# Laying 50,000 edges on 128 partitions in place of 125, with 176 filling edges

## The chip, the cores and the metric

The kernel runs on one core of one Trainium2 chip. The metric is the device time of one execution in microseconds. Before the change three runs gave 6500.01, 6503.61 and 6505.77 us, with a median of 6503.61 us.

## The reference, cut to what matters

The reference runs four graph layers over one graph of 50,000 nodes (128 features each) and 50,000 edges. Each layer normalises the rows of `x`, applies a ReLU, and adds the layer's result back to `x`. Every layer has the same core, a weighted sum over edges:

```python
msg = xw[row] * norm[:, None]                       # one row per edge, gathered by its source
out = jax.ops.segment_sum(msg, col, num_segments=N) # summed by its destination
```

The edge list comes in as `src`, `dst`, `edge_type_4` and two weight vectors, each of 50,000 elements; `dst` is sorted. One layer sums along the reversed edges as well, and one scales its edge weights by the least and the greatest of them.

## The kernel before, in words

Nodes are padded from 50,000 to `NPAD` = 49 * 1024 = 50,176 and worked in `NG` = 49 groups of 1024 (8 blocks of 128). Each group owns 9 tiles of 128 edge slots: one for each block, and one for what overflows. A table `meta` in device memory holds a record of 8 words for each slot, once for the forward and once for the reversed edges. The later stages read a record's source node, fetch that row with an indirect DMA on GpSimd, and sum the rows by TensorE with one-hot matrices.

The stage that the change touches is `place_edges` (L184). It is the first stage, and decides for each edge which slot it gets. The edges lie in SBUF as `EP` = 125 partitions by `ET` = 400 columns, so one column is 125 edges and partition p holds 400 consecutive edges. Eight columns (`UN`) are a chunk, so there are `CH` = 50 chunks.

- SyncE (L244 to L255) loads five edge vectors, one DMA each, on the semaphore `s_load`. Then it loads the layers' weights (30 DMAs, L248), and, when GpSimd has written the tile `empty`, fills the two tables with empty records (L251).
- VectorE first waits for all five loads (L301), then computes keys and the 8-word payloads `pay` on whole 125x400 tiles (L304 to L346). After that it works column by column. `hots` (L358) writes four one-hot tiles, `hot` (L365) and `hotc` (L367), for the next column, and a multiply-and-sum (L418) reads the column's ranks out of PSUM. `begin` (L371) and `finish` (L391) end a chunk: `finish(i - 1)` runs in the middle of chunk i and writes the slot numbers `idx` of chunk i - 1 (L409).
- TensorE does eleven matmuls of 392 columns for each column of edges (ranks before and after, a histogram, six for the weight sums), and at the ends of a chunk 32 more on `p_over`. Its weights `before`, `after` and `ones` are 125x125 tiles.
- ScalarE scales the one-hot tiles by the weights (L456).
- GpSimd (L257 to L287) waits for `idx` of a chunk and then issues 16 indirect DMAs, each of which scatters one column's 125 records of 32 bytes into one of the two tables (L282). There are 2 * 400 of them. After the last it waits until all have landed, and the next stage begins behind that.

`idx` has a place of its own for every chunk, so VectorE never waits for GpSimd's scatters through a semaphore. The constants `EP` and `ET` (L29) are used by name everywhere in the stage, and in `place_late` (L526 on), whose work runs only when a group's overflow exceeds its ninth tile.

Of the kernel before, what the change touches and what calls it, by code (L numbers as in the profile page):

```python
# [6 lines left out]
I32 = mybir.dt.int32  # L7
# [4 lines left out]
NODES, EDGES, D, TYPES = 50000, 50000, 128, 4  # L12
P = 128
J = 8
GN = P * J
NG = -(-NODES // GN)
NPAD = NG * GN
# [4 lines left out]
LAST_P = (NODES - (NG - 1) * GN) // J  # L22
# [3 lines left out]
ROUNDS = 1 + -(-(EDGES - 2 * P) // P)  # L26
R_EXTRA = NG * CAP
SLOTS = R_EXTRA + (ROUNDS - 1) * NG * P
EP, ET = 125, 400  # L29
MW = 8  # L30
W_NODE, W_TYPED, W_COL, W_EW, W_PLAIN = range(5)
EPS = 1e-5
UN = 8
CH = ET // UN
NS = 2
OVER = float(1 << 23)
assert NG % 2 == 1 and EP * ET == EDGES and ET % UN == 0 and R_EXTRA % P == 0 and SLOTS < 1 << 23 and LAST_P * J + (NG - 1) * GN == NODES


class Scope:  # L40
# [5 lines left out]
    def sb(self, name, shape, dt):  # L46
        return self.nc.alloc_sbuf_tensor(f"{self.prefix}_{name}", shape, dt)
# [4 lines left out]
    def sem(self, name):  # L52
        return self.nc.alloc_semaphore(f"{self.prefix}_{name}")
# [130 lines left out]
def place_edges(nc, m, w, src, dst, etype, w_in, w_out):  # L184

    with nc.cleanup_on_exit():
        sb, sem = nc.alloc_sbuf_tensor, nc.alloc_semaphore
        ps = nc.alloc_psum_tensor
        names = ("fwd", "rev")
        ends = {"fwd": sb("dst_sb", [EP, ET], I32), "rev": sb("src_sb", [EP, ET], I32)}  # L190
        et = sb("type_sb", [EP, ET], I32)
        ws = {"fwd": sb("w_in_sb", [EP, ET], F32), "rev": sb("w_out_sb", [EP, ET], F32)}
        ew = sb("ew_sb", [EP, ET], F32)
        ti, tj, tk = (sb(f"tmp_{n}", [EP, ET], I32) for n in "ijk")
        tf, tb = sb("tmp_f", [EP, ET], F32), sb("tmp_b", [EP, ET], BF16)
        key = sb("key", [EP, ET, 2 * NS], F32)
# [29 lines left out]
        ph, pt = ps("p_hist", [P, 512], F32), ps("p_t", [P, 512], F32)  # L226

        s_load, s_weights, s_c, s_zero, s_empty, s_filled = (sem(f"e_{n}") for n in ("load", "weights", "const", "zero", "empty", "filled"))
        s_dve, s_hot, s_hotw, s_rest = (sem(f"e_{n}") for n in ("dve", "hot", "hotw", "rest"))
        s_rank, s_ranked = [sem(f"e_rank{i}") for i in range(NS)], [sem(f"e_ranked{i}") for i in range(NS)]  # L230
        s_begin, s_hotg, s_over, s_pick, s_post = (sem(f"e_{n}") for n in ("begin", "hotg", "over", "pick", "post"))
        s_end, s_idx, s_pay, s_ready, s_order, s_near = (sem(f"e_{n}") for n in ("end", "idx", "pay", "ready", "order", "near"))
        s_sent = [[sem(f"e_sent{i}_{u}") for u in range(UN)] for i in range(NS)]
        s_mt, s_mr, s_mb, s_deg, s_inv, s_root = (sem(f"e_{n}") for n in ("mt", "mr", "mb", "deg", "inv", "root"))
        BEGIN, END = 6, 10

        def many(ap):
            return ap[:, :].rearrange("p (c u) -> p c u", u=UN)
# [4 lines left out]
        with nc.Block() as block:  # L243
            @block.sync  # L244
            def _(sp):
                for t, a in ((ends["fwd"], dst), (ends["rev"], src), (et, etype), (ws["fwd"], w_in), (ws["rev"], w_out)):
                    sp.dma_start(t[:, :], a.rearrange("(p t) -> p t", t=ET)).then_inc(s_load, 16)
                for t, a in w.loads:  # L248
                    sp.dma_start(t if isinstance(t, bass.AP) else t[:, :], a).then_inc(s_weights, 16)
                sp.wait_ge(s_empty, 4)  # L250
                for s in names:  # L251
                    sp.dma_start(m.meta[s][0:R_EXTRA, :].rearrange("(p a) w -> p (a w)", p=P),
                                 empty[:, :, :].rearrange("p a w -> p (a w)")).then_inc(s_filled, 16)
                sp.wait_ge(s_load, 16 * 5)
                sp.wait_ge(s_weights, 16 * len(w.loads))  # L255

            @block.gpsimd  # L257
            def _(pool):
                pool.memset(before[:, :], 1.0).then_inc(s_zero, 1)
                pool.memset(after[:, :], 1.0).then_inc(s_zero, 1)  # L260
                pool.wait_ge(s_zero, 2)
                pool.affine_select(out=before[:, :], in_=before[:, :], compare_op=ALU.is_gt, fill=0.0,
                                   base=0, pattern=[[1, EP]], channel_multiplier=-1).then_inc(s_c, 1)
                pool.affine_select(out=after[:, :], in_=after[:, :], compare_op=ALU.is_ge, fill=0.0,
                                   base=0, pattern=[[-1, EP]], channel_multiplier=1).then_inc(s_c, 1)
                pool.iota(empty[:, :, 0], [[0, R_EXTRA // P]], base=0, channel_multiplier=1).then_inc(s_empty, 1)
                pool.iota(empty[:, :, 1], [[0, R_EXTRA // P]], base=0,
                          channel_multiplier=TYPES).then_inc(s_empty, 1)
                pool.memset(empty[:, :, 2:3].bitcast(F32), -1.0).then_inc(s_empty, 1)
                pool.memset(empty[:, :, 3:MW], 0).then_inc(s_empty, 1)  # L270
                pool.iota(steps[:, :], [[P, ROUNDS - 1]], base=P, channel_multiplier=0,
                          allow_small_or_imprecise_dtypes=True).then_inc(s_c, 1)
                pool.iota(aside[:, :], [[1, CH * NS * UN]], base=R_EXTRA, channel_multiplier=CH * NS * UN,
                          allow_small_or_imprecise_dtypes=True).then_inc(s_c, 1)
                pool.wait_ge(s_filled, 32)
                pool.wait_ge(s_pay, 1)
                for c in range(CH):
                    pool.wait_ge(s_idx, c + 1)
                    for u in range(UN):
                        for i, s in enumerate(names):  # L280
                            at = (c * NS + i) * UN + u
                            pool.indirect_dma_start(  # L282
                                m.meta[s][:, :], bass.IndirectOffsetOnAxis(ap=idx[:, at:at + 1], axis=0),
                                pay[s][:, c * UN + u, :], None).then_inc(s_sent[i][u], 16)
                for i in range(NS):
                    for u in range(UN):
                        pool.wait_ge(s_sent[i][u], CH * 16)  # L287

            @block.vector
            def _(dve):  # L290
# [7 lines left out]
                link(dve.scalar_tensor_tensor(out=raw[:, 0:NB], in0=m.iota[0:EP, 0:NB], scalar=256.0, in1=fold[:, 0:NB],  # L298
                                              op0=ALU.is_ge, op1=ALU.mult)).wait()
                link(dve.tensor_tensor(code[:, :], m.iota[0:EP, 0:NB], raw[:, 0:NB], ALU.add))  # L300
                dve.wait_ge(s_load, 16 * 5)  # L301
                link.wait()

                link(dve.reduce_max(wm[:, 0:1], ws["fwd"][:, :], AXX))  # L304
# [1587 lines left out]
def program(nc, p, out):  # L1892
    m, w = Mem(nc), Weights(nc, p)
    constants(nc, m)
    place_edges(nc, m, w, p["src"], p["dst"], p["edge_type_4"], p["edge_weight"], p["edge_weight_n2"])
    gates = Gates(nc, m, w)
    dense_in(nc, m, w, gates, p["x"])
    gcn_first(nc, m, w)
    rgcn_first(nc, m, w)
    rgcn_second(nc, m, w)  # L1900
    gate_out(nc, m, gates)
    gated(nc, m, gates)
    gcn_middle(nc, m, "gcn_2", m.A, m.B, w.W3[0], w.b3[0])
    gcn_middle(nc, m, "gcn_3", m.B, m.A, w.W3[1], w.b3[1])
    gcn_last(nc, m, m.A, w.W3[2], w.b3[2], out)
# [19 lines left out]
```

## Time and profile before

| | us |
|---|---|
| median of three runs | 6503.61 |
| the profiled execution's own time | 6502.3 |
| its span, first to last instruction | 6500.6 |
| GpSimd's first scatter starts | 73.46 |
| GpSimd's last scatter starts | 1297.31 |

The profile is of one execution. All times in its rows are counted from the first instruction of the span. 1.7 us of the execution's own time lie outside the span. The engines are PE (TensorE matmul), PEld (TensorE weight load), DVE (VectorE), ACT (ScalarE), POOL (GpSimd) and SP (SyncE). The duration of a POOL row for an indirect DMA is the time in which GpSimd prepares the transfer, and not the transfer itself; a row of the SP queue is likewise the issue alone.

### The profile page before, as it was taken

How to read it: one execution, taken by the hardware profiler on the slowest of the kernel's cores; microseconds unless marked ns; L12 is line 12 of the kernel's file. 1: busy time of each engine (PE TensorE's matmuls, PEld its weight loads, DVE VectorE, ACT ScalarE, POOL GpSimd, SP SyncE). 2: the span in 40 equal slices, each digit the busy share in tenths (PEclk: the TensorE clock that was granted, in tenths of full speed). 3: DMA queues.
4: the chain of work that ended last, by engine and by line, in shares of the span. 5: the costliest groups of instructions: out<-in, count | busy, mean ns of one | idle time of the engine just before them, and what ended most of it. 6: DMA issues, size and time to landing. Idle time of an engine off the chain costs nothing. (4 is left out here: it accounts for less than half of the span.)

```text
span 6500.6 us, 108672 instructions
## 1 busy us (share of the span) xinstructions
PE 5261.8 (81%) x25729; PEld 3580.9 (55%) x25729; DVE 4175.2 (64%) x15188; ACT 2913.5 (45%) x6519; POOL 4591.4 (71%) x4402
## 2 busy tenths in 40 slices
PE   6888888256899899987777999899867767776776
PEld 4555555155566555544445888566545555554554
DVE  8999999377566444436666999688834333333444
ACT  5666666277577622224443222477722222221000
POOL 4888888733677477757775777577667767776776
PEclk9999999678899999998888999999978777777887
DMA  1000000066799888877885666688844444444565
GB/s 41 3 3 3 3 3 3 4 240 237 269 362 363 321 285 308 311 256 268 281 275 186 230 231 228 238 315 309 292 135 143 141 126 139 145 138 154 181 190 165
DMA packets 355624, 1222.81 MB, mean 188 GB/s; under 512 B 102863, under 2 KB 110433, under 8 KB 329909
## 3 DMA queue, kind: packets, MB, share of 16 engines
q1 hardware_dynamic: 216724, 982.46, 40.8%
q0 software_dynamic: 138784, 239.18, 15.1%
q14 instruction: 88, 0.71, 0.0%
q8 instruction: 28, 0.46, 0.0%
HBM read 597.10 MB, written 623.29 MB: 188 GB/s over the span
## 5 line engine op out<-in xcount | busy, mean ns | idle before, releaser
L731 POOL DMA_INDIRECT gath<-table_a,slots_fwd x1323 | 1293.6, 978 | 494.0 <-issue 359.9
L731 POOL DMA_INDIRECT gath<-typed,slots_fwd x882 | 868.6, 985 | 372.6 <-issue 251.7
L731 POOL DMA_INDIRECT gath<-table_b,slots_fwd x882 | 880.2, 998 | 323.9 <-issue 248.4
L282 POOL DMA_INDIRECT meta_fwd<-pay_fwd,idx x400 | 491.0, 1227 | 183.8 <-issue 182.8
L282 POOL DMA_INDIRECT meta_rev<-pay_rev,idx x400 | 490.6, 1226 | 121.9 <-issue 121.9
L731 POOL DMA_INDIRECT gath<-table_b,slots_rev x441 | 442.0, 1002 | 171.7 <-issue 133.8
L456 ACT ACTIVATE hotw<-hotc,part_fwd 125x128 bf16<-125x128 bf16 x1200 | 393.9, 391 | 341.9 <-DVE hotc L367 340.4
L477 PE MATMUL p_weights<-hot,hotw 125*128 125x392 bf16 x2400 | 466.8, 331 | 17.6 <-ACT hotw L456 2.0
L418 DVE CUSTOM_DVE_ANT_0 junk<-p_rank,hot 125x392 f32<-125x392 f32 x800 | 418.0, 559 | 31.5 <-PE p_rank L477 27.8
L826 PE MATMUL gcn_agg<-gcn_onehot,gath 128*128 128x128 f32 x1568 | 294.1, 313 | 170.3 <-DMA gath<-table_b,slots_fwd 84.7
L1823 ACT ACTIVATE gcn_h<-gcn_hb,dinv 128x128 f32<-128x128 f32 x784 | 239.7, 388 | 365.5 <-DVE gcn_hb L1799 361.4
L456 ACT ACTIVATE hotw<-hotc,part_rev 125x128 bf16<-125x128 bf16 x1200 | 387.8, 386 | 0.0
L826 PE MATMUL gcn_agg<-gcn_onehot_all,gath 128*128 128x512 f32 x392 | 309.3, 934 | 85.4 <-DMA gath<-table_a,slots_fwd 44.5
L1195 PE MATMUL gcn_first_pt<-w_typed,gcn_first_hT 128*128 128x512 f32 x784 | 353.8, 594 | 0.0
L1799 DVE SCALAR_TENSOR_TENSOR gcn_hb<-w_l_b,root_degree,gcn_pn 128x128 f32<-128x128 f32 x784 | 211.3, 343 | 217.9 <-PE gcn_pn L960 217.9
L826 PEld LDWEIGHTS gcn_agg<-gcn_onehot,gath 128*128 128x128 f32 x1568 | 223.8, 202 | 228.2 <-issue 224.2
L763 DVE COPY gcn_val<-slots_fwd 128x9 f32 (+1 forms) x98 | 19.7, 201 | 508.1 <-PE gcn_agg L826 490.6
L477 PEld LDWEIGHTS p_weights<-hot,hotw 125*128 125x128 bf16 x2400 | 214.9, 98 | 238.0 <-ACT hotw L456 107.9
L1195 PE MATMUL rgcn_first_pt<-w_typed,rgcn_first_hT 128*128 128x512 f32 x784 | 344.8, 593 | 0.0
L1814 ACT COPY gcn_aggS<-gcn_agg 128x1024 f32<-128x1024 f32 x98 | 99.3, 1013 | 473.6 <-PE gcn_agg L826 473.6
L960 PEld LDWEIGHTS gcn_pn<-w_l,gcn_aggS 128*128 128x128 f32 x1568 | 241.1, 233 | 85.6 <-issue 85.6
L1888 ACT COPY gcn_last_aggS<-gcn_last_agg 128x1024 f32<-128x1024 f32 x49 | 49.6, 1013 | 531.0 <-PE gcn_last_agg L826 531.0
(326 smaller groups left out, 13034.9 us busy)
## 6 DMA issues: line engine op xcount, KB each, us to landing
typed<-gcn_first_tab SPq DMA_DIRECT2D x49, 2048.0 KB
typed<-rgcn_first_tab SPq DMA_DIRECT2D x49, 2048.0 KB
gate_sums<-gate_out_u SPq DMA_DIRECT2D x49, 1024.0 KB
gated_u<-gate_sums SPq DMA_DIRECT2D x49, 1024.0 KB
table_a<-dense_a SPq DMA_DIRECT2D x49, 512.0 KB, 2.6
x_state<-dense_x SPq DMA_DIRECT2D x49, 512.0 KB, 3.6
gcn_first_xt<-x_state SPq DMA_DIRECT2D x49, 512.0 KB
x_state<-gcn_first_xo SPq DMA_DIRECT2D x49, 512.0 KB
```

The lines of the kernel that those rows point to most:

```text
L282: pool.indirect_dma_start(m.meta[s][:, :], bass.IndirectOffsetOnAxis(ap=idx[:, at:at + 1], axis=0), pay[s][:, c * UN + u, :], None).then_i ...
L418: dve.tensor_tensor_reduce(out=junk[n][:, :], in0=pr[:, n, 0:NB], in1=hot[u % RING][:, n, :], scale=1.0, scalar=0.0, op0=ALU.mult, op1=ALU ...
L456: last = act.activation(hotw[u % RING][:, n, k, :], hotc[u % RING][:, n, :], ACT.Copy, scale=col(part[s][k], i * UN + u))
L477: return pe.matmul(out, w, x, start=False, stop=True, skip_group_check=True)
L731: pool.indirect_dma_start(self.m.gath[par][k][:, :], None, self.table, bass.IndirectOffsetOnAxis(ap=at, axis=0)).then_inc(self.s_gath[par] ...
L826: return pe.matmul(out, w, x, start=False, stop=True, skip_group_check=True)
L960: last = pe.matmul(pn[:, i, :], aT[:, j * P:(j + 1) * P], W[:, :], start=True, stop=True)
L1195: pe.matmul(self.bank(j)[:, :], hT[:, j * P:(j + 1) * P], self.W[:, :], start=True, stop=True).then_inc(self.s_pt, 1)
L1799: last = dve.scalar_tensor_tensor(out=v3(hb[par])[:, j, :], in0=b[:, :], scalar=col(m.root, g * J + j), in1=pn[:, j, :], op0=ALU.mult, op1 ...
L1814: act.copy(aggS[par][:, :], agg[par][:, :]).then_inc(s_ev, 1)
L1823: last = act.activation(h[par][:, j * D:(j + 1) * D], hb[par][:, j * D:(j + 1) * D], ACT.Relu, scale=col(m.dinv2, g * J + j))
L1888: act.copy(aggS[par][:, :], agg[par][:, :]).then_inc(s_ev, 1)
```

## The change

`EP` becomes 128 and `ET` becomes 392, so there are 49 chunks of eight columns. Partitions 0 to 126 hold 392 consecutive edges each; partition 127 holds the last 216 edges and then 176 filling edges. A filling edge goes from a padding node (50,000 to 50,175) to itself; its type and weights are copies of those of the first 176 edges. GpSimd writes the padding nodes' numbers into the tile `pads` with an iota ahead of its other work.

The five loads become fifteen DMAs: five of 127 partitions, five of the 216 last elements, three that fill partition 127 of the type and the weights, and two from `pads` to partition 127 of the two ends, for which SyncE waits.

```diff
-EP, ET = 125, 400
+EP, ET = P, NPAD // P
+LAST_E, PADS = EDGES - (P - 1) * ET, NPAD - EDGES
...
+        pads = sb("pads", [1, PADS], I32)
...
-                    sp.dma_start(t[:, :], a.rearrange("(p t) -> p t", t=ET)).then_inc(s_load, 16)
+                    sp.dma_start(t[0:P - 1, :], a[0:(P - 1) * ET].rearrange("(p t) -> p t", t=ET)).then_inc(s_load, 16)
+                    sp.dma_start(t[P - 1:P, 0:LAST_E], a[(P - 1) * ET:EDGES].rearrange("(p t) -> p t", p=1)).then_inc(s_load, 16)
+                for t, a in ((et, etype), (ws["fwd"], w_in), (ws["rev"], w_out)):
+                    sp.dma_start(t[P - 1:P, LAST_E:], a[0:PADS].rearrange("(p t) -> p t", p=1)).then_inc(s_load, 16)
+                sp.wait_ge(s_pads, 1)
+                for s in names:
+                    sp.dma_start(ends[s][P - 1:P, LAST_E:], pads[:, :]).then_inc(s_load, 16)
...
+                pool.iota(pads[:, :], [[1, PADS]], base=EDGES, channel_multiplier=0).then_inc(s_pads, 1)
...
-                dve.wait_ge(s_load, 16 * 5)
+                dve.wait_ge(s_load, 16 * LOADS)
```

`LOADS` is 15. SyncE's own wait at the end of its block becomes `16 * LOADS` too. Nothing else of the stage is edited; its tiles and loops follow `EP`, `ET` and `CH`.

## Rows read from the trace of the kernel before

**Rows 1.** The page's first part: busy time, share and instructions of each engine.
```profile
PE 5261.8 (81%) x25729; PEld 3580.9 (55%) x25729; DVE 4175.2 (64%) x15188; ACT 2913.5 (45%) x6519; POOL 4591.4 (71%) x4402
```
**Rows 2.** Windows: stretch, its length, busy us by engine, PE clock, DMA share, GB/s.
```profile
600.00:800.00 200.00, 169.17 (x1045) 107.36 (x1046) 182.17 (x723) 138.66 (x422) 160.39 (x131) 1.00 0.09 3
...
1250.00:1300.00 50.00, 0.00 (x0) 0.00 (x0) 0.00 (x0) 0.00 (x0) 38.74 (x33) 0.50 0.09 4
```
**Rows 3.** Groups by line and shape, 0 to 1400 us: busy us, mean ns | idle before.
```profile
L282 POOL DMA_INDIRECT meta_fwd<-pay_fwd,idx x400 | 491.0, 1227 | 183.8 <-issue 182.8 <-DVE idx L409 0.9
...
L477 PEld LDWEIGHTS p_weights<-hot,hotw 125*128 125x128 bf16 x2400 | 214.9, 98 | 238.0 <-ACT hotw L456 107.9 <-issue 0.7
...
L477 PEld LDWEIGHTS p_rank<-hot,before 125*125 125x125 bf16 x800 | 105.8, 137 | 18.8 <-issue 4.5
```
**Rows 4.** Timeline, DVE's slot numbers and POOL's scatters: start us, duration us, what.
```profile
72.18 0.17 DVE L409 CAST idx<-c_slot 125x16 f32 x1 [0.22 <-DVE c_slot L406]
...
73.46 1.36 POOL L282 DMA_INDIRECT meta_fwd<-pay_fwd,idx  x1 [62.16 <-issue]
...
1178.85 0.30 DVE L409 CAST idx<-c_slot 125x16 int32<-125x16 f32 x1
...
1193.96 0.17 DVE L409 CAST idx<-c_slot 125x16 int32<-125x16 f32 x1 [0.15 <-DVE c_slot L406]
...
1297.31 1.19 POOL L282 DMA_INDIRECT meta_rev<-pay_rev,idx  x1 [0.30 <-issue]
```
**Rows 5.** Timeline of POOL in a later stage: gathers of 128 rows, back to back.
```profile
5600.04 0.94 POOL L731 DMA_INDIRECT gath<-table_b,slots_fwd  x1 [0.30 <-issue]
5601.29 0.94 POOL L731 DMA_INDIRECT gath<-table_b,slots_fwd  x1 [0.30 <-issue]
```
**Rows 6.** Groups by line and shape on POOL, whole span: the dearest gathers' mean.
```profile
L731 POOL DMA_INDIRECT gath<-table_b,slots_fwd x882 | 880.2, 998 | 323.9 <-issue 248.4 <-PEq L819 35.7 <-PEq L951 20.1
```
**Rows 7.** DMA view, 100 to 1180 us: packets, bytes; issues by line.
```profile
DMA packets 22492, 3.68 MB, mean 3 GB/s; under 512 B 18972, under 2 KB 22486, under 8 KB 22486
...
q0 software_dynamic: 22486, 3.63, 8.5%
...
meta_rev<-pay_rev,idx POOLq DMA_INDIRECT x352, 2.6
```
**Rows 8.** Timeline: the first of the five loads' issues, and DVE's first work behind them.
```profile
4.40 0.37 SPq L247 DMA_DIRECT2D dst_sb<-in_dst  x1
...
15.33 0.57 DVE L304 TENSOR_REDUCE w_mm<-w_in_sb 125x1 f32<-125x400 f32 x1 [2.16 <-DMA w_out_sb<-in_edge_weight_n]
```
**Rows 9.** Windows: edge loads (125 partitions), table fill (128), the last store (106).
```profile
7.00:8.50 1.50, 0.00 (x0) 0.00 (x0) 1.41 (x1) 0.00 (x0) 1.50 (x3) 1.00 0.33 125
...
25.00:30.00 5.00, 0.00 (x0) 0.00 (x0) 4.79 (x13) 0.00 (x0) 0.00 (x0) 1.00 0.97 412
...
6494.00:6496.00 2.00, 0.00 (x0) 0.00 (x0) 0.00 (x0) 0.00 (x0) 0.00 (x0) 0.50 0.13 53
```
**Rows 10.** Timeline inside one column: a scatter, and a pair of `hotc` that meets it.
```profile
604.16 1.19 POOL L282 DMA_INDIRECT meta_fwd<-pay_fwd,idx  x1 [0.30 <-issue]
...
604.64 0.70 DVE L367 TENSOR_SCALAR hotc<-iota_code,key_near 125x128 bf16<-125x128 bf16 x2
```
**Rows 11.** Groups by line and shape on DVE, 100 to 1150 us (scatters running).
```profile
L365 DVE TENSOR_SCALAR hot<-iota_code,key_near 125x392 bf16<-125x392 bf16 x729 | 250.5, 384 | 16.7 <-DVE key_near L353 16.7
```
**Rows 12.** The same, 38 to 73 us (before the first scatter).
```profile
L365 DVE TENSOR_SCALAR hot<-iota_code,key_near 125x392 bf16<-125x392 bf16 x26 | 7.2, 318 | 0.5 <-DVE key_near L353 0.3
```
**Rows 13.** Timeline of DVE before the first scatter: four columns, chunk's end, four columns, `finish`.
```profile
50.09 0.55 DVE L365 TENSOR_SCALAR hot<-iota_code,key_near 125x392 bf16<-125x392 bf16 x2
...
57.63 0.08 DVE L418 DVE_READ_ACCUMULATOR2_ANT rank<- 125x1 f32 x1
...
72.33 0.55 DVE L365 TENSOR_SCALAR hot<-iota_code,key_near 125x392 bf16<-125x392 bf16 x2
```
**Rows 14.** Waits of DVE, 100 to 1170 us: us in total, times, longest.
```profile
DVE junk L418 <- PE p_rank L477: 22.1, 49, 0.6
```

More of the change, by code:

```diff
@@ L36 @@
 OVER = float(1 << 23)
-assert NG % 2 == 1 and EP * ET == EDGES and ET % UN == 0 and R_EXTRA % P == 0 and SLOTS < 1 << 23 and LAST_P * J + (NG - 1) * GN == NODES
+assert NG % 2 == 1 and NODES == EDGES and LAST_E + PADS == ET and ET % UN == 0 and R_EXTRA % P == 0 and SLOTS < 1 << 23 and LAST_P * J + (NG - 1) * GN == NODES
 class Scope:
@@ L228, in place_edges @@
         s_load, s_weights, s_c, s_zero, s_empty, s_filled = (sem(f"e_{n}") for n in ("load", "weights", "const", "zero", "empty", "filled"))
+        s_pads = sem("e_pads")
         s_dve, s_hot, s_hotw, s_rest = (sem(f"e_{n}") for n in ("dve", "hot", "hotw", "rest"))
@@ L234, in place_edges @@
         s_mt, s_mr, s_mb, s_deg, s_inv, s_root = (sem(f"e_{n}") for n in ("mt", "mr", "mb", "deg", "inv", "root"))
-        BEGIN, END = 6, 10
+        BEGIN, END, LOADS = 6, 10, 15
         def many(ap):
@@ L253, in _ @@
                                  empty[:, :, :].rearrange("p a w -> p (a w)")).then_inc(s_filled, 16)
-                sp.wait_ge(s_load, 16 * 5)
+                sp.wait_ge(s_load, 16 * LOADS)
                 sp.wait_ge(s_weights, 16 * len(w.loads))
```

## The prediction

> **What bounds the kernel now.** I read the busy shares first. They name TensorE (81%) and then GpSimd (71%) [rows 1], but that is a mean over stages, and the change edits only the first, so the windows of that stage come next. Between 600 and 800 us DVE is busy for 182 of 200 us and POOL for 160. Between 1250 and 1300 us every engine stands still but POOL [rows 2]. The timeline shows why: DVE writes its last slot numbers at 1193.96, while POOL's last scatter starts at 1297.31 and ends at 1298.5 [rows 4]. The next stage waits for that.
>
> POOL's 800 scatters run from 73.46 to 1297.31, which is 1223.85 / 799 = 1.532 us each: 1.227 busy, and 0.30 that the profile calls issue. For slot numbers POOL waited 0.9 us in all [rows 3]. A chunk of 16 costs POOL 24.5 us. DVE delivers one every (1178.85 - 72.18) / 48 = 23.06 us [rows 4]. So POOL is the bound by a little and DVE is close behind. Whatever POOL gains per scatter counts only until DVE is the bound.
>
> **The change, part by part.** Sums are made against the profiled execution, 6502.3 us, which is 1.3 below the median.
>
> *Sixteen scatters fewer.* At today's price that is 16 * 1.532 = 24.5 us on POOL. Where DVE is the bound it is one chunk of DVE's, about 23 us.
>
> *The price of a scatter of 128 records.* No row shows one. In the DMA view 704 scatters (352 into each table) made 22486 packets. Of all packets, 22492 less 18972 were of 512 bytes or more, and six of those belong to another queue. That leaves 3514, or five for a scatter [rows 7]. A scatter carries 125 * 32 = 4000 bytes, so five packets hold 25 records each: the transfer is cut over five DMA engines. A count of 128 can be cut over 16 with eight on each. The nearest row is a gather, prepared by the same engine for 128 rows: 0.94 us and 0.30 of issue, back to back at 1.25 [rows 5], 0.998 in the mean of the dearest group [rows 6]. The other end is today's 1.227 grown by 128/125, 1.256. I take the gather's, 0.99 + 0.30 = 1.29, because count and cut are the same there, and only direction and record size differ. A chunk then costs POOL 16 * 1.29 = 20.6 us, under DVE's 23.06. DVE becomes the bound.
>
> *DVE's chunk.* Its instructions cost by columns, not partitions, so 23.06 would stay but for one thing. A `hotc` pair that began at 604.64, inside a scatter from 604.16 to 605.35, took 0.70 us and ended with the scatter [rows 10]. `hot` costs 384 ns in the mean while scatters run and 318 ns before the first [rows 11, 12]: 66 ns * 16 = 1.06 us of a chunk. So DVE is held by the later part of a scatter. Without scatters, four columns take 57.63 - 50.09 = 7.54 us, and a chunk's end, four more columns and `finish` 72.33 - 57.63 = 14.70: a chunk of 22.24 us [rows 13]. If a scatter is 0.25 us shorter, what it loses is most likely of the part that holds DVE. I take half the relief, 22.6 us, between 22.2 and 23.06. The Trainium skill ("SBUF — State Buffer", "A bandwidth-pool intuition that's wrong (but worth ruling out)") says that GpSimd and VectorE in a two-port operation block each other, and its case is GpSimd waiting for VectorE. By that direction alone DVE gains nothing and the time is that of the third rival; the row above shows VectorE waiting as well.
>
> *TensorE.* With 128 weight columns in place of 125, the loads of `before`, `after` and `ones` may cost 98 ns and not 137, as those of 128 columns do [rows 3]. DVE waited for the ranks 22.1 us in 46 chunks [rows 14], so the gain is between 0 and 22 us. I take 0, because a chunk's matmul columns stay.
>
> *The loads.* This part costs. Five loads of 125 partitions show a DMA share of 0.33 at 125 GB/s: 5.3 of 16 engines, 23.7 GB/s each. A transfer of 128 partitions shows 0.97, one of 106 shows 0.13, two engines at about 25 GB/s each [rows 9]. The counts fit the greatest divisor of the partition number up to 16: five for 125, sixteen for 128, two for 106. 127 is prime, so each of the new main loads goes through one engine, and all five through the same one if, as I assume, the choice starts at the same place each time. Today an engine carries 5 * 25 * 1600 = 200,000 bytes; then 5 * 127 * 1568 = 995,680. The 795,680 more take 33.6 us at 23.7 GB/s, or 31.2 at 25.5. DVE waits for them, as it does today until 15.33 [rows 8]. Its set-up up to the first column, some 23 us, shrinks by 2%, 0.4 us. I take a shift of DVE's start by 33 us, between 30 and 38. The Trainium skill ("DMA: Bandwidth & Descriptors", "Why a DMA increments its semaphore by 16 and not by 1") names 127 partitions as one engine, and speaks against this edit as the rows do; it also notes uneven cuts over all 16 engines for some copies of GpSimd's own queue, which would be the second rival if SyncE's queue made them.
>
> *The rest costs nothing.* SyncE issues ten more DMAs at about 0.4 us [rows 8]. Behind them and behind the wait for `pads` stand 30 weight loads, first needed after 1300 us, and the two table fills. Part of these queues behind the loads on the one engine and lands some 40 us later than today, but POOL then waits for slot numbers until about 105. That cover is worth 62 us today [rows 4]; without it, each us of fill would delay POOL by one. The iota, under 0.5 us, lies in the same wait. The filling edges take empty slots of the last group, so later stages issue the same gathers.
>
> **The sum.** First slot numbers: 72.18 + 33 = 105.2. The last but one chunk: 105.2 + 47 * 22.6 = 1167.4. POOL then has 32 scatters left (the last chunk's numbers come 15 us later, inside the first 16): 32 * 1.29 = 41.3, end at 1208.7. Today's end is 1298.5, so 90 us are saved: 6502.3 - 90 = 6412 us. Its own range is 6386 to 6425 (chunk 22.1 to 22.8, start 30 to 38).
>
> **The rivals.**
> *Scatters keep their price (slower).* Then POOL stays the bound and pays for the late start: 106.5 + 783 * 1.532 + 1.2 = 1307, 8.7 us later than today, 6511. If the busy part grows with the records, a scatter costs 1.56, the end is 1330, and the time 6534. It decides from 1.521 us a scatter upward: (1298.5 - 107.7) / 783. For it speaks that scatters are dearer than gathers today and nothing shows direction apart from count; against it the five packets.
> *The loads spread.* If 127 partitions go over many engines, DVE starts about 2 us earlier than today (it waited 2.16 [rows 8]): 6412 - 33 - 2 = 6377. Against it stands the 106-partition store.
> *DVE is held as long as before.* Chunk 23.06: 47 * 0.46 = 22 us more, 6434. For it: the collisions depend on phase, and a shorter scatter starts more often while POOL is behind.
> *A price between.* Up to 1.41 us POOL still keeps up with DVE's 22.6. At 1.48 POOL is the bound: 107.7 + 783 * 1.48 = 1266.5, 32 us saved, 6470.
>
> **How the numbers follow.** My forecast has 0.50, DVE held as before (6425 to 6445) 0.20, the spread loads 0.12, the old price 0.13, the price between 0.05. The range 6374 to 6448 takes in the first three, 0.82. All signs but the old price's are faster. Of its 0.13, half ends near 6511 and half near 6534; 0.2%, about what a measurement of this kernel can tell, is 13 us, so 6511 counts as the same. That gives faster 0.87, same 0.06, slower 0.07.
>
> **What would show it.** After the change the scatters' row should say 392 for each table with a mean near 0.98 us; a mean above 1.2 is the first rival. POOL's idle time put down to `idx` should grow from 0.9 to some 90 us. DVE's first reduction should start near 48 us, with a DMA share near 0.06 up to there; a start before 20 is the second rival. `hot` should fall to about 350 ns, and the distance of slot numbers to 22.6 us. The last scatter should end near 1209. The prediction is wrong if that end does not move, or if later stages change.

## The result, and the profile after

The changed kernel takes 6420.7 us (median of 6 runs, 6411.12 to 6429.94); the kernel before took 6503.04 us on the same chip (6 runs, 6493.27 to 6505.85). The ratio is 0.9875, with a 95% interval of 0.9863 to 0.9888. The forecast was 6412 us, between 6374 and 6448. The profiled execution of the changed kernel took 6412.55 us, with a span of 6410.8.

The page's first part, after, answers to [rows 1]. TensorE and DVE lost 1% of their busy time, about 42 and 45 us; POOL lost 197.

```profile
PE 5220.1 (81%) x25609; PEld 3477.3 (54%) x25609; DVE 4130.4 (64%) x15105; ACT 2898.5 (45%) x6470; POOL 4394.4 (69%) x4387
```

Groups by line and shape of the first stage, after (busy us, mean ns | idle before, and what ended it); the first two answer to the scatters of [rows 3]. A scatter takes 0.964 us (into the other table 1.025) where it took 1.227. POOL's idle time put down to `idx` grew from 0.9 us to 191.9; 95.1 of them are the wait before the first scatter, which before the change stood under issue with 62.16 [rows 4]. The weight loads of the tile `before` fell from 137 ns to 98.

```profile
L292 POOL DMA_INDIRECT meta_rev<-pay_rev,idx x392 | 401.9, 1025 | 119.6 <-issue 119.6
...
L292 POOL DMA_INDIRECT meta_fwd<-pay_fwd,idx x392 | 378.0, 964 | 296.8 <-DVE idx L419 191.9 <-issue 104.9
...
L487 PEld LDWEIGHTS p_rank<-hot,before 128*128 128x128 bf16 x784 | 73.1, 98 | 40.2 <-issue 4.8
```

The DMA view, after, 135 to 1150 us, answers to [rows 7]. No scatter has a packet of 512 bytes or more any longer, and there are 22998 / 719 = 32 packets for a scatter as before; sixteen shares of eight records hold 8 * 32 = 256 bytes each. From issue to landing a scatter takes 2.1 us in place of 2.6. The bytes tell one thing more. Before, 3.63 MB for 704 scatters were 5156 bytes each, where the records are 4000; after, 2.99 MB / 719 are 4159, where the records are 4096. The traces keep each packet's size: a scatter had five packets of 800 bytes, eleven of 100 and sixteen of 4 before, and has sixteen of 256 and sixteen of 4 after.

```profile
DMA packets 23003, 3.03 MB, mean 3 GB/s; under 512 B 22998, under 2 KB 22998, under 8 KB 22998
...
q0 software_dynamic: 22998, 2.99, 2.7%
...
meta_rev<-pay_rev,idx POOLq DMA_INDIRECT x360, 2.1
```

The timeline of the start, after, answers to [rows 8] (start us, duration us, what, the idle time before and what ended it), with a window of its DMA share. SyncE's second issue of a one-row load, which follows the second main load, lasts 7.8 us, and the tables' fill is issued at 56. The DMA engines are 7% busy at 24 GB/s, about the share of one engine of sixteen. DVE starts at 48.45 where it started at 15.33.

```profile
4.40 0.34 SPq L250 DMA_DIRECT2D dst_sb<-in_dst  x1
...
7.54 7.84 SPq L251 DMA_DIRECT2D src_sb<-in_src  x1
...
48.45 0.56 DVE L314 TENSOR_REDUCE w_mm<-w_in_sb 128x1 f32<-128x392 f32 x1 [35.41 <-DMA src_sb<-pads]
...
56.00 0.43 SPq L261 DMA_DIRECT2D meta_fwd<-empty  x1
```
```profile
20.00:30.00 10.00, 0.00 (x0) 0.00 (x0) 0.00 (x0) 0.00 (x0) 0.00 (x0) 1.00 0.07 24
```

The slot numbers and scatters, after, answer to [rows 4]: first the first ones, then the last chunk but one, the last chunk, and the last scatter.

```profile
105.52 0.17 DVE L419 CAST idx<-c_slot 128x16 f32 x1 [0.22 <-DVE c_slot L416]
...
106.67 1.15 POOL L292 DMA_INDIRECT meta_fwd<-pay_fwd,idx  x1 [95.14 <-DVE idx L419]
...
1166.84 0.17 DVE L419 CAST idx<-c_slot 128x16 int32<-128x16 f32 x1
...
1182.32 0.35 DVE L419 CAST idx<-c_slot 128x16 int32<-128x16 f32 x1 [0.15 <-DVE c_slot L416]
...
1206.99 0.96 POOL L292 DMA_INDIRECT meta_rev<-pay_rev,idx  x1 [0.31 <-issue]
```

POOL now waits for DVE at the start of a chunk. A chunk takes DVE (1166.84 - 105.52) / 47 = 22.58 us where it took 23.06. The last scatter ends at 1207.95, 90.55 us earlier than before.

The next rows are groups of DVE, after, 135 to 1150 us. `hot` answers to [rows 11]; below it stand `hotc` and `late`, one of the short instructions of `finish`, and then these two in the kernel before, 100 to 1150 us.

```profile
L375 DVE TENSOR_SCALAR hot<-iota_code,key_near 128x392 bf16<-128x392 bf16 x718 | 241.7, 377 | 16.3 <-DVE key_near L363 16.3
...
L377 DVE TENSOR_SCALAR hotc<-iota_code,key_near 128x128 bf16<-128x128 bf16 x718 | 149.4, 249 | 0.0
...
L408 DVE COPY late<-c_sum 128x16 f32 x45 | 7.9, 175 | 11.2 <-DVE c_sum L406 11.2
```
```profile
L367 DVE TENSOR_SCALAR hotc<-iota_code,key_near 125x128 bf16<-125x128 bf16 x728 | 167.6, 286 | 0.0
...
L398 DVE COPY late<-c_sum 125x16 f32 x45 | 25.3, 562 | 11.2 <-DVE c_sum L396 11.2
```

### The profile page after: what moved, and what is told of

The parts are those of the page before. It is cut to its first block and busy times, and to the rows that moved or that the text cites. A ratio compares the mean times of both kernels' runs of the same rounds, so it can differ in the third digit from the quotient of the medians.

```text
span 6410.8 us, 108184 instructions
## 1 busy us (share of the span) xinstructions
PE 5220.1 (81%) x25609; PEld 3477.3 (54%) x25609; DVE 4130.4 (64%) x15105; ACT 2898.5 (45%) x6470; POOL 4394.4 (69%) x4387
## 5 line engine op out<-in xcount | busy, mean ns | idle before, releaser
L292 POOL DMA_INDIRECT meta_fwd<-pay_fwd,idx x392 | 378.0, 964 | 296.8 <-DVE idx L419 191.9
L466 ACT ACTIVATE hotw<-hotc,part_fwd 128x128 bf16<-128x128 bf16 x1176 | 386.3, 391 | 307.3 <-DVE hotc L377 297.2
L292 POOL DMA_INDIRECT meta_rev<-pay_rev,idx x392 | 401.9, 1025 | 119.6 <-issue 119.6
L487 PE MATMUL p_weights<-hot,hotw 128*128 128x392 bf16 x2352 | 456.9, 330 | 14.4 <-ACT hotw L466 10.5
L428 DVE CUSTOM_DVE_ANT_0 junk<-p_rank,hot 128x392 f32<-128x392 f32 x784 | 409.9, 559 | 32.2 <-PE p_rank L487 31.7
L466 ACT ACTIVATE hotw<-hotc,part_rev 128x128 bf16<-128x128 bf16 x1176 | 380.2, 386 | 0.0
L487 PEld LDWEIGHTS p_weights<-hot,hotw 128*128 128x128 bf16 x2352 | 211.4, 98 | 223.2 <-ACT hotw L466 95.6
```

What stands on the lines that cost most here:

```text
L292: pool.indirect_dma_start(m.meta[s][:, :], bass.IndirectOffsetOnAxis(ap=idx[:, at:at + 1], axis=0), pay[s][:, c * UN + u, :], None).then_i ...
L428: dve.tensor_tensor_reduce(out=junk[n][:, :], in0=pr[:, n, 0:NB], in1=hot[u % RING][:, n, :], scale=1.0, scalar=0.0, op0=ALU.mult, op1=ALU ...
L466: last = act.activation(hotw[u % RING][:, n, k, :], hotc[u % RING][:, n, :], ACT.Copy, scale=col(part[s][k], i * UN + u))
L487: return pe.matmul(out, w, x, start=False, stop=True, skip_group_check=True)
```

## The experiments

My theory A: the number of records of a scatter decides over how many DMA engines it is cut (the greatest divisor up to 16); the fewer records each engine gets, the shorter POOL is busy with a scatter. The main loads follow the same rule and go through one engine, which puts DVE's start 33 us late. The rivals: a scatter is shorter because of anything else in the change (128 partitions in the tiles, the alignment, the 98 ns weight loads), and the late start is due to the ten extra DMAs or the wait for `pads`.

**e1_split_loads**: after, with each load of 127 partitions cut into 112 and 15.

```diff
-                    sp.dma_start(t[0:P - 1, :], a[0:(P - 1) * ET].rearrange("(p t) -> p t", t=ET)).then_inc(s_load, 16)
+                    for lo, hi in ((0, 112), (112, P - 1)):
+                        sp.dma_start(t[lo:hi, :], a[lo * ET:hi * ET].rearrange("(p t) -> p t", t=ET)).then_inc(s_load, 16)
...
-        BEGIN, END, LOADS = 6, 10, 15
+        BEGIN, END, LOADS = 6, 10, 20
```

> The changed kernel with each main load of 127 partitions cut into one of 112 and one of 15 partitions. Theory A (127 partitions go through one DMA engine and delay the start of everything behind them): 112 partitions can go over 16 engines and 15 over 15, so VectorE's first reduction starts at 13 to 16 us in place of 48.45, and the last scatter ends 33 us earlier, at about 1175 us. Against 6412.55 us of the changed kernel's profiled execution that is about 6379 us. Theory B (the late start is hidden, GpSimd or the table fill sets the pace): the last scatter stays near 1208 us and the time near 6412 us.

6376.1 us (median of 4 runs, 6366.12 to 6382.78), before beside it 6496.18 (8 runs): a ratio of 0.981, 0.9794 to 0.9827, wholly below the change's interval. The timeline of its DVE and the row of its scatters by source line (duration in ns at its least, median and most; first and last start in us):

```profile
13.39 0.56 DVE L315 TENSOR_REDUCE w_mm<-w_in_sb 128x1 f32<-128x392 f32 x1 [0.36 <-DMA src_sb<-pads]
```
```profile
L293 POOL DMA_INDIRECT meta_fwd<-pay_fwd,idx x392: 952/959/1531, 72.0 to 1170.3; - x196
```

DVE starts 35.06 us earlier than after the change, with five more DMAs and the same wait for `pads`. The last scatter into the forward table starts 35.4 us earlier (1170.3 against 1205.7 in the same row of the changed kernel, shown below). So the late start came from loading 127 partitions at once, and neither from more DMAs nor from the wait for `pads`. By its ratio this kernel is faster than the changed one.

**e2_before_120** and **e3_before_124**: the kernel before, with 120 or 124 of the 125 records scattered.

```diff
-                                m.meta[s][:, :], bass.IndirectOffsetOnAxis(ap=idx[:, at:at + 1], axis=0),
-                                pay[s][:, c * UN + u, :], None).then_inc(s_sent[i][u], 16)
+                                m.meta[s][:, :], bass.IndirectOffsetOnAxis(ap=idx[0:120, at:at + 1], axis=0),
+                                pay[s][0:120, c * UN + u, :], None).then_inc(s_sent[i][u], 16)
```

> The kernel before, with each scatter taking the first 120 of the 125 records of a column; the other 5 records of each column are left out. Theory A (the price of a scatter goes with the records that each DMA engine gets): 120 is cut over 15 engines with 8 records each, as against 5 with 25, so a scatter takes 0.94 to 1.0 us in place of 1.227; VectorE becomes the bound at about 22.6 us a chunk, the last scatter ends near 1198 us and the time is about 6402 us. Theory B (the price goes with the number of records, or is that of a scatter as such): 1.18 to 1.23 us a scatter, GpSimd stays the bound, and the time is 6465 to 6503 us.

> The kernel before, with each scatter taking the first 124 of the 125 records of a column; one record of each column is left out. Theory A: 124 is cut over 4 engines with 31 records each. From 0.944 us at 8 and 1.187 at 25 an estimate is 14 ns for each record of an engine, so the usual scatter takes 1.27 us in place of 1.187, the 800 scatters cost GpSimd 69 us more, and the time is about 6571 us. Theory B: one record fewer, 1.18 us, and the time is 6494 to 6503 us.

**e6_after_127** and **e7_after_112**: the same edit of the changed kernel, with 127 or 112 of 128 records.

> The changed kernel with each scatter taking the first 127 of the 128 records of a column; one record of each column is left out. Theory A (127 is prime, so all records go through one DMA engine, and the price goes with an engine's records): from 0.956 us at 8 records and 1.318 at 31 an estimate is 16 ns a record, so 2.8 us a scatter, between 2.5 and 3.3; 784 of them at 3.1 us with the issue make the first stage some 2440 us long and the kernel about 7640 us. Theory B (GpSimd spreads a count that does not divide over all 16 engines): 0.96 us a scatter and a time within 20 us of the changed kernel's 6412.55 us.

> The changed kernel with each scatter taking the first 112 of the 128 records of a column; 16 records of each column are left out. 112 is cut over 16 engines with 7 records each. Theory A: a scatter takes 0.94 us, no more than 0.02 under the changed kernel's 0.956, and VectorE stays the bound, so the last scatter ends within 3 us of 1208 us. The drain at the end of GpSimd's block is 8 us if it goes with 16 engines in use, and under 2.7 us if it goes with the number of records.

The scatters into the forward table by source line, of before, e2, e3, after, e6 and e7 in this order (the medians for the other table are within 1 ns of these):

```profile
L282 POOL DMA_INDIRECT meta_fwd<-pay_fwd,idx x400: 1182/1187/1744, 73.5 to 1295.8; - x134
```
```profile
L282 POOL DMA_INDIRECT meta_fwd<-pay_fwd,idx x400: 989/993/1546, 73.8 to 1192.9; - x134
```
```profile
L282 POOL DMA_INDIRECT meta_fwd<-pay_fwd,idx x400: 1313/1318/1501, 74.8 to 1375.8; - x134
```
```profile
L292 POOL DMA_INDIRECT meta_fwd<-pay_fwd,idx x392: 952/958/1536, 106.7 to 1205.7; - x196
```
```profile
L292 POOL DMA_INDIRECT meta_fwd<-pay_fwd,idx x392: 2542/2548/2729, 107.8 to 2344.1; - x196
```
```profile
L292 POOL DMA_INDIRECT meta_fwd<-pay_fwd,idx x392: 936/942/1622, 107.5 to 1198.5; - x196
```

The medians in order of the records that one engine gets, if the greatest divisor holds:

| records | engines with records | on each | median us |
|---|---|---|---|
| 112 (e7) | 16 | 7 | 0.942 |
| 128 (after) | 16 | 8 | 0.958 |
| 120 (e2) | 15 | 8 | 0.993 |
| 125 (before) | 5 | 25 | 1.187 |
| 124 (e3) | 4 | 31 | 1.318 |
| 127 (e6) | 1 | 127 | 2.548 |

One record fewer makes a scatter dearer from 125 to 124, and 2.7 times as long from 128 to 127; from 125 to 120, five fewer make it cheaper. Of the causes named above, only the cut orders these rows. From 8 records to 127 it is (2.548 - 0.958) / 119 = 13.4 ns for each further record on an engine, but this is a mean and no straight line: from 8 to 25 it is 11.4 ns (e2, before), from 25 to 31 it is 21.8 (before, e3), and from 31 to 127 it is 12.8 (e3, e6). The size of a share and the number of engines change together here, so their prices are not told apart, except at the top: one record fewer on each of 16 engines is worth 16 ns, and 16 engines in place of 15 with 8 records each are worth 35 ns.

The DMA views show the cut itself for e3 and e6: there are (17645 - 15441) / 553 = 4.0 packets of 512 bytes or more for each of e3's scatters, and (15092 - 14777) / 315 = 1.0 of 2 KB or more for each of e6's.

```profile
DMA packets 17649, 3.08 MB, mean 3 GB/s; under 512 B 15441, under 2 KB 17645, under 8 KB 17645
```
```profile
DMA packets 15094, 3.71 MB, mean 4 GB/s; under 512 B 14462, under 2 KB 14777, under 8 KB 15092
...
q0 software_dynamic: 15092, 3.70, 47.2%
```

The last row has the queue's share of 16 engines. 47.2% is more than one engine can give, so others are busy too. By the traces' packet sizes a scatter of e6 has one packet of 2048 bytes and one of 2016, which are the 127 records, and beside them fifteen of 256 and fifteen of 252, which are fifteen times 127 * 4 bytes. e3 has four of 992 (31 records) and twelve of 124 (31 * 4). So in before, e3 and e6 the packets are those of sixteen shares with the same count, and only the divisor's number of them hold records. In pieces of a record or of 4 bytes that makes 16 * 127 = 2032 for e6, 400 before and 128 after. That GpSimd's time goes into these pieces fits the table in the main, but no run shows it, and e2 and after, with 128 pieces each, still differ by 35 ns.

e2 has the old tiles, alignment and weight loads (137 ns in its trace too) and gains more than the change: 6382.85 us, 0.9823 (0.9807 to 0.9839). It has no late loads. So neither the 128 partitions nor the 98 ns loads were needed; the count was. It came out 19 us below what I expected; 6 of them are there because I counted from 6502.3 and the kernel before took 6496.18 beside it. Its last scatter ends at 1195.2, where I had put it near 1198, and SyncE's first issue of the next stage comes 105 us earlier than before (1200.96 against 1305.85); the other 8 of its 113 us lie in later stages, which were not edited, and are not explained.

e3 takes 6571.76 us, 1.0117 (1.01 to 1.0134): POOL is the bound and pays 799 scatters at 1.630 us. That this is one microsecond beside the expectation is luck. I had put the usual scatter at 1.27 us where it took 1.318, and 69 us on top of 6502.3 where it was 76 on top of 6496.18. e6 takes 7533.72 us in one run, where I had put 7640: its scatter took 2.548 us, between my bounds but under the 2.8 that I counted with. e7 takes 6404.82 us in one run (before beside it 6495.93) and missed: its last scatter ends at 1200.67, 7 us before that of the changed kernel, where I had put it within 3. DVE's chunk was 22.42 us, against 22.58 in the changed kernel and 22.57 in e1, which has the same scatters. How 16 ns less for a scatter does this is not shown.

The Trainium skill ("DMA: Bandwidth & Descriptors", "Why a DMA increments its semaphore by 16 and not by 1") gives this divisor rule and names 127 partitions as one engine. The loads here agree, and so do the records of the scatters. It also says that GpSimd's queue gives some direct copies of 127 partitions all 16 engines; e6's scatters, which are indirect, have their records in one packet of 2048 bytes and one of 2016, and take 2.548 us, so they are not among those copies.

**e4_before_113_loads**: the kernel before, with its loads cut into 113 and 12 partitions (and the two waits for them counting ten DMAs): the late start alone.

```diff
-                    sp.dma_start(t[:, :], a.rearrange("(p t) -> p t", t=ET)).then_inc(s_load, 16)
+                    for lo, hi in ((0, 113), (113, EP)):
+                        sp.dma_start(t[lo:hi, :], a[lo * ET:hi * ET].rearrange("(p t) -> p t", t=ET)).then_inc(s_load, 16)
```

> The kernel before, with each load of 125 partitions cut into one of 113 (a prime number) and one of 12; nothing else changes. Theory A: 113 partitions go through one engine, 912,000 bytes in place of 200,000, at 23.7 GB/s 30 us more; VectorE's first reduction starts near 45 us in place of 15.33, GpSimd's first scatter near 103 us, and since GpSimd is the bound from there on the time is about 6532 us. Theory B (the loads spread over engines, or the late start is made up for later): within 5 us of 6503 us.

6520.14 us (median of 5), a ratio of 1.004 (1.0026 to 1.0054): 24 us slower where I expected 30. In its trace DVE starts 28.3 us later than before, the last scatter 28.5 us later. Its DVE, its DMA share from 10 to 35 us (0.07 at 27 GB/s), and its scatters, which cost what they did:

```profile
43.61 0.57 DVE L305 TENSOR_REDUCE w_mm<-w_in_sb 125x1 f32<-125x400 f32 x1 [30.44 <-DMA w_out_sb<-in_edge_weight_n]
```
```profile
10.00:35.00 25.00, 0.00 (x0) 0.00 (x0) 3.10 (x4) 0.00 (x0) 1.30 (x3) 1.00 0.07 27
```
```profile
L283 POOL DMA_INDIRECT meta_fwd<-pay_fwd,idx x400: 1182/1187/1743, 102.0 to 1324.3; - x134
```

So loads of 113 partitions, a prime number, are late in the other kernel too, and nothing of the gain comes from the loads.

**e5_no_scatter**: after, without the scatters and the waits for them; only the first stage is read.

```diff
-                    for u in range(UN):
-                        for i, s in enumerate(names):
-                            at = (c * NS + i) * UN + u
-                            pool.indirect_dma_start(
...
+                    pass
```

> The changed kernel without its 784 scatters; every record stays empty, and of the time only the first stage is read. Theory A (scatters hold VectorE, and the shorter ones hold it less): without any, hot costs 318 ns and hotc 249 ns as before the first scatter, and slot numbers come every 22.2 us, 0.4 us less than the 22.58 us of the changed kernel. Theory B (22.58 us is VectorE's own pace, scatters hold it no more): 22.5 to 22.6 us a chunk. The wait at the end of GpSimd's block (a drain of 8.06 us after the change, 2.67 before) should be under 2.7 us if scatters cause it.

The rows of its slot numbers, of the last of them but one, and, from 135 to 1150 us, of `junk` (the multiply-and-sum), `hot` and `hotc`:

```profile
L411 DVE CAST idx<-c_slot x49: 174/175/177, 105.9 to 1160.7; 128x16 f32 x47, 128x16 int32<-128x16 f32 x2
```
```profile
1145.67 0.18 DVE L411 CAST idx<-c_slot 128x16 int32<-128x16 f32 x1
```
```profile
L420 DVE CUSTOM_DVE_ANT_0 junk<-p_rank,hot 128x392 f32<-128x392 f32 x734 | 385.7, 563 | 45.3 <-PE p_rank L479 41.0
L367 DVE TENSOR_SCALAR hot<-iota_code,key_near 128x392 bf16<-128x392 bf16 x734 | 202.3, 318 | 16.6 <-DVE key_near L355 16.6
...
L369 DVE TENSOR_SCALAR hotc<-iota_code,key_near 128x128 bf16<-128x128 bf16 x734 | 151.2, 249 | 0.0
```

Without scatters DVE needs (1145.67 - 105.9) / 47 = 22.12 us for a chunk and 318 ns for `hot`. This is not its own work alone, since it waits 41.0 us for TensorE's ranks (25.2 in the changed kernel in the same window). The same group in e6, with scatters of 2.548 us, 150 to 1500 us, and in e3, with 1.318 us, 0 to 1400 us:

```profile
L375 DVE TENSOR_SCALAR hot<-iota_code,key_near 128x392 bf16<-128x392 bf16 x686 | 441.3, 683 | 15.6 <-DVE key_near L363 15.6
```
```profile
L365 DVE TENSOR_SCALAR hot<-iota_code,key_near 125x392 bf16<-125x392 bf16 x798 | 226.5, 325 | 17.8 <-DVE key_near L353 17.7
```

So scatters hold DVE: `hot` takes 318 ns without them, 377 after, 384 before, 683 where they are longest. But the hold does not grow with a scatter's length: in e3, with longer scatters than before, `hot` takes 325 ns. The Trainium skill ("SBUF — State Buffer", "A bandwidth-pool intuition that's wrong (but worth ruling out)") says that one of the two fully blocks when GpSimd meets a two-port operation of VectorE, and its case is GpSimd waiting for VectorE; here VectorE waits while GpSimd works on scatters, by 365 ns at the most in these means.

## Why the prediction was right

**The bound.** It passed from POOL to DVE as forecast. Of the 191.9 us of idle time that end with `idx`, 95.1 are the one wait before the first scatter, which the forecast of some 90 left out, so 97 lie in the loop.

**The scatter.** I took 0.99 us from the gathers; it is 0.964 and 1.025 by table, 0.995 in the mean. The five packets had given the right reason, the cut, and e2, e3 and e6 show it apart from the rest of the change. They were not the whole of it: the eleven packets of 100 bytes beside them were overlooked, so "cut over five engines" holds for the records alone. The rivals with the old price and with a price between are out.

**DVE's chunk.** I took 22.6 us, half the relief, and it is 22.58; e5 puts the chunk without scatters at 22.12. The whole came out right by luck, because its parts did not. I let `hot` fall to 350 ns, and it fell from 384 to 377, 0.1 us for 16 of them. The relief lay elsewhere. `hotc` runs in pairs that overlap, so its busy time counts and not its mean: (167.6 / 728 - 149.4 / 718) * 16 = 0.35 us a chunk, and in e5 it has the same 249 ns. The other place is four short instructions of `begin` and `finish` (`c_pos`, `late`, `c_far`, `c_over`). `late` fell the most, from 562 ns to 175; they overlap as well, and by the times at which DVE's instructions end in the two traces they gave 0.29 us together. That is 0.74, more than the 0.48 that the chunk lost. By the same count some 0.3 went back into the multiply-and-sum, 0.1 of them in waiting for the ranks (25.2 us in 45 chunks of the changed kernel, 21.7 in 45.5 before); the rest is not settled. Nor is the reason confirmed that a shorter scatter holds DVE less: e3's scatters are longer than before, and its chunk is shorter, 22.86 us. The rival in which DVE is held as before (23.06) did not come.

**The loads.** I had put the shift at 33 us, and it is 48.45 - 15.33 = 33.1; the first slot numbers were put at 105.2 and came at 105.52. The rival with spread loads is out, by the share of 0.07 and by e1. SyncE's ten more issues did not take 0.4 us each, as I had put: four of them lasted 7.0 to 7.8 us. So the fills were issued at 56.0 where before it was 22.2, and landed 5.9 and 9.6 us after. That cost nothing, as forecast, since POOL waited for slot numbers until 106.67.

**The sum.** The last scatter's end was put at 1208.7 and is at 1207.95. What the prediction did not have is the end of GpSimd's block. The drain there took 2.67 us before and 8.06 after (row by source line, before and then after), so SyncE's first issue of the next stage is at 1220.86 where it was at 1305.85, 85.0 us earlier and not 90.5.

```profile
L243 POOLq DRAIN  x1: 2672/2672/2672, 1300.2 to 1300.2; - x1
```
```profile
L246 POOLq DRAIN  x1: 8062/8062/8062, 1209.3 to 1209.3; - x1
```

The rest of the program took 5189.9 us against 5194.8, so the profiled executions differ by 6502.3 - 6412.55 = 89.75 us and the medians by 82. The 4.8 us are of the size by which runs of one kernel differ (19 us over the six after), and what makes runs differ that much I have not settled. So it is luck that the profiled execution came within 1 us of the forecast: the drain, which the prediction did not have, took back what the later stages happened to give.

## What to carry to other kernels

The number of partitions or records of a transfer decides over how many DMA engines it is cut, so look at every transfer whose count a change touches, in both directions: here one edit spread the scatters' records over 16 engines in place of 5 and took the loads from 5 to 1. Where a count must be awkward, cut it (112 + 15 in place of 127 gave back 35 us of the start). And where two engines are close (24.5 against 23.06 us a chunk), the gain is set by the second one, and by how far the first holds it.

## What the runs showed of the hardware

- A scatter with an awkward count moves more than its records: 5156 bytes for 4000 before, and in e6 3.70 MB / 315 = 11.7 KB for 4064, at a DMA share of 47.2%.
- GpSimd's drain after the scatters varies: 0.04 us without them (e5), 0.63 with records on one engine (e6), 1.37 with four and with fifteen (e3, e2), 2.67 with five (before), 8.06 with sixteen (after and e1) and 9.21 with sixteen and fewer records (e7). In these runs it is long only where all sixteen have records; why is open.
- SyncE's issues got long behind the loads of 127 partitions: those of one row behind the second to the fifth load lasted 7.0 to 7.8 us, and in e1, with the loads on 15 and 16 engines, 0.25. One such load is 127 * 1568 bytes, by an estimate 8.3 us at 24 GB/s, so SyncE seems to be held until the one engine has caught up.
- DVE's chunk doesn't simply follow the scatter's length: 22.42, 22.58, 22.52, 23.06 and 22.86 us at medians of 0.942, 0.958, 0.993, 1.187 and 1.318 us, and 31.49 at 2.548. At 1.318 POOL was further behind than at 1.187; whether the phase of the two engines explains it was not tried.
